# Biases carried by a free input feature, and input sums made ahead of the last stage

**Profiler page.** One profiled execution on the slowest core, in us unless ns is written; L12 is line 12 of the kernel. 1 busy time (PEld: TensorE's weight loads), 2 busy tenths in 40 slices (PEclk: granted clock), 3 DMA queues, 4 the chain that ended last, 5 costly groups with the idle time before them and its releaser, 6 DMA issues. The chain is left out here.

```text
span 757.5 us, 16495 instructions
## 1 busy us (share of the span) xinstructions
PE 702.4 (93%) x5389; PEld 601.7 (79%) x5389; DVE 530.4 (70%) x1214; ACT 416.6 (55%) x965; POOL 407.6 (54%) x442
## 2 busy tenths in 40 slices
PE   6898988987999999899999999999899979999995
PEld 3576655666998899799888878788788868999995
DVE  5789866789576948986659965154369964677686
ACT  4668766757748855993026545544236526444441
POOL 4003777647788778800237777720147878243442
PEclk9999997999999999999869999999999999999998
DMA  9602654302322271000057667630048875889997
GB/s 285 219 29 77 194 151 153 126 29 78 107 92 78 93 208 38 1 2 3 22 144 205 198 191 215 203 111 0 15 120 251 258 215 205 288 256 303 285 294 236
DMA packets 96894, 113.24 MB, mean 149 GB/s; under 512 B 8908, under 2 KB 87352, under 8 KB 96568
## 3 DMA queue, kind: packets, MB, share of 16 engines
q1 hardware_dynamic: 83000, 74.43, 34.2%
q0 software_dynamic: 13824, 37.91, 13.9%
HBM read 59.71 MB, written 52.59 MB: 148 GB/s over the span
## 5 line engine op out<-in xcount | busy, mean ns | idle before, releaser
L897 POOL DMA_INDIRECT ys<-xs x144 | 149.3, 1037 | 74.1 <-ACT xs L945 42.4
L755 POOL DMA_INDIRECT rows<-ring,place x128 | 125.2, 978 | 43.2 <-issue 41.0
L1802 PE MATMUL pYb<-we_sb,xsT 128*128 x576 | 146.0, 395 | 2.0 <-ACT xsT L945 1.0
L1802 PEld LDWEIGHTS pYb<-we_sb,xsT 128*128 128x128 f32 x576 | 104.8, 196 | 22.1 <-issue 9.8
L1623 PE MATMUL qb<-wq,qx 128*128 128x392 f32 x256 | 96.0, 524 | 11.0 <-DVE qkv L1206 11.0
L945 ACT ACTIVATE xs<-pYb,xs 128x256 f32<-128x256 f32 x144 | 60.4, 471 | 79.7 <-PE pYb L1802 79.7
L1623 PEld LDWEIGHTS qb<-wq,qx 128*128 128x128 f32 x256 | 49.1, 201 | 46.6 <-issue 14.5
L1412 DVE SCALAR_TENSOR_TENSOR Vr<-bank,twoI 128x512 f16<-128x512 f32 x123 | 74.8, 678 | 12.5 <-PE bank L1722 12.5
L945 ACT ACTIVATE xsT<-pYb 128x512 f32<-128x512 f32 x72 | 42.9, 597 | 53.3 <-PE pYb L1790 53.3
L929 POOL TENSOR_TENSOR xin<-xin,yin 128x1024 f32<-128x1024 f32 x16 | 38.6, 2413 | 61.6 <-DMA yin<-ys 61.5
L945 ACT ACTIVATE Xr<-bank 128x512 f16<-128x512 f32 x100 | 57.3, 612 | 9.9 <-PE bank L1735 7.6
(11 more groups left out here) (242 smaller groups left out, 1623.8 us busy)
## 6 DMA issues: line engine op xcount, KB each, us to landing
xs<-rows SPq DMA_DIRECT2D x144, 129.0 KB, 2.7
yin<-ys SPq DMA_DIRECT2D x32, 512.0 KB, 6.5
ring<-in_x SPq DMA_DIRECT2D x16, 512.0 KB, 8.7
xin<-in_x SPq DMA_DIRECT2D x16, 512.0 KB, 5.5
out<-obuf SPq DMA_DIRECT2D x16, 512.0 KB, 3.7
v_dram<-qkv SPq DMA_DIRECT2D x16, 256.0 KB, 2.6
GR<-v_dram SPq DMA_DIRECT2D x16, 256.0 KB
ys<-xs POOLq DMA_INDIRECT x144, 3.3
```

What stands on the lines that cost most here:

```text
L755: gp.indirect_dma_start(rows[r], bass.IndirectOffsetOnAxis(ap=place[:, q, r, t:t + 1], axis=0), ring[q % 3][:, t, columns(r)], None).then_ ...
L897: gp.indirect_dma_start(ys[r], bass.IndirectOffsetOnAxis(ap=xs[slot][:, t, id_of(r)].bitcast(I32), axis=0), xs[slot][:, t, x_of(r)], None) ...
L1802: ins = mm(pYs[n % 2][:, t], xsT[n % 2][:, t, c], we_sb[:, c, bass.ds(at, D)], start=(c == 0), stop=(c == DC - 1))
```

**Old kernel.**

- time, median of 3 (lowest to highest): 753.64 us (752.57 to 754.05)
- profiled execution: its time, its span: 759.23 us, 757.5 us
- TensorE busy, share of the span: 702.4 us, 93%
- VectorE busy: 530.4 us, 70%
- ScalarE busy: 416.6 us, 55%
- GpSimd busy: 407.6 us, 54%
- moved by DMA: 113.24 MB, mean 149 GB/s
- mean granted TensorE clock, of full speed: 0.97

**Computes.**

```python
xn = (x - mean) / sqrt(var + 1e-5)                 # over the 256 features
# branch 1: for each batch, a recursive least-squares memory over 2048 tokens, H = 128
Q, K, V = xn @ Wq.T + bq, xn @ Wk.T + bk, xn @ Wv.T + bv
for t: A -= outer(A u, A u) / (1 + u.A u);  M += outer(v, s * A u / (1 + u.A u));  o = M @ q
attn = o @ Wo.T + bo
# branch 2: 8 experts, the 2 best of softmax(xn @ Wg + bg), gates renormalised to sum 1
ffn = sum_e gate[e] * (We[e] @ xn + be[e])
out = x + attn + ffn
```

**Change tried.** The first feature's weight row is subtracted from all rows of `We`. Since the features of a token sum to zero, the product stays the same and the first feature no longer counts; it is set to 1 in the rows that go to the experts, and its weight row is replaced by `be + bo`. The subtraction and the sum run on VectorE before and inside the first gather of blocks, from a broadcast copy of the first row. The table of gates, its split, its masks, its transposes and the fourth projection matmul go.

The tiles of `x` in the last stage become five deep. Three of them are loaded early in the kernel and summed with the first experts' result by GpSimd after the first 40 pairs, so beside the panel update; the loads of the first experts' result of five chunks move ahead of the last stage as well. GpSimd's sum of a chunk is issued in four pieces. VectorE adds the projection and the ready sum first, and the second experts' result one chunk later; the last chunk is finished and stored in two halves. The transposes of the second factorization start two pairs later.

```diff
     FIRST_PAIRS = 40
     BIG = 8388608.0
     Y_PARTS = ((0, 10), (10, 21), (21, 32))
-    Y_AFTER = 24
+    Y_AFTER = (24, 26)
     V_AFTER = SLOTS
+    XIN = 5
+    EARLY = 3
 
     x_v = x.rearrange("b (k p) d -> k p b d", p=P)
     out_v = out.rearrange("b (k p) d -> k p b d", p=P)
...
                 psC = ps("psC", [P, RANKS, QT_TILES, E])
 
 
+            with ExitStack() as s2r:
+                first_row = sb_in(s2r)("first_row", [P, E * D])
             with ExitStack() as s2f:
...
                 sb = sb_in(s3b)
                 with ExitStack() as sw:
-                    xin = [sb_in(sw)(f"xin{i}", [P, B, D]) for i in range(2)]
+                    xin += [sb_in(sw)(f"xin{i}", [P, B, D]) for i in range(XIN - EARLY)]
                 work = sb("work", [P, BLK, BLK])
...
             for k in range(2 * QK):
                 sp.wait_ge(rows_out[k], 2 * SENT)
             sp.dma_start(wo_land[:], wo).then_inc(out_weights_loaded, 16)
-            for n in range(B * 3):
-                sp.dma_start(be_land[(E + 1) * n:(E + 1) * (n + 1), :], be_bo).then_inc(out_weights_loaded, 16)
+
+            def load_x_again(k):
+                sp.dma_start(xin[k % XIN][:], x_v[k]).then_inc(in_loaded[k % XIN], 16)
+
+            def load_y0(k):
+                if k >= 2:
+                    sp.wait_ge(in_summed, B * (k - 1))
+                sp.dma_start(yin0[k % 2][:], ys_v[0][k]).then_inc(in_loaded[k % XIN], 16)
+
+            for k in range(EARLY):
+                load_x_again(k)
             sp.wait_ge(tail_out, 16 * RANKS * E)
             sp.wait_ge(spare_out, 16 * RANKS)
             sp.wait_ge(table_ready, 1)
+            sp.wait_ge(product, max(product_at.at[s, HALVES, "F", 0] for s in range(NS)))
+            sp.dma_start(first_row[:], we[0:1, :].rearrange("a n -> (a n)").partition_broadcast(P)).then_inc(fold_loaded, 16)
+            sp.dma_start(be_land[0:1], be_bo[0:E, :].unsqueeze(0)).then_inc(fold_loaded, 16)
+            sp.dma_start(bo_land[0:1, :], be_bo[E:E + 1, :]).then_inc(fold_loaded, 16)
             sp.wait_ge(by_dve, dve_at.n)
             sp.wait_ge(by_act, act_at.n)
             for n in range(RANKS * PAIRS):
                 r, slot = n // PAIRS, n % SLOTS
+                if n == PAIRS + SLOTS:
+                    for s in range(SLOTS):
+                        sp.wait_ge(ys_sent[s], uses(s, PAIRS) * 32)
+                    load_y0(0)
+                    load_y0(1)
+                elif n == FIRST_PAIRS + SLOTS:
+                    for k in range(2, XIN):
+                        load_y0(k)
                 if n >= SLOTS:
                     sp.wait_ge(ys_sent[slot], n // SLOTS * 32)
...
                 if 0 <= k < K:
                     sp.dma_start(GR[:, grp(k), 0:P], v_dram[k]).then_inc(v_loaded, 16)
 
-            def load_first(k, par):
-                sp.dma_start(xin[par][:], x_v[k]).then_inc(in_loaded[par], 16)
-                sp.dma_start(yin0[par][:], ys_v[0][k]).then_inc(in_loaded[par], 16)
-
             def load_other(k, par):
                 sp.dma_start(yin1[par][:], ys_v[1][k]).then_inc(y1_loaded[par], 16)
 
...
                 sp.dma_start(out_v[k], obuf[par][:]).then_inc(out_stored[par], 16)
 
             sp.wait_ge(y_full, len(Y_PARTS) * NJ)
-            for s in range(SLOTS):
-                sp.wait_ge(ys_sent[s], uses(s, PAIRS) * 32)
-            load_first(0, 0)
-            load_first(1, 1)
+            for k in range(EARLY, XIN):
+                load_x_again(k)
             for s in range(SLOTS):
                 sp.wait_ge(ys_sent[s], uses(s) * 32)
             load_other(0, 0)
             load_other(1, 1)
-            for k in range(K):
+            for k in range(K - 1):
                 par = k % 2
                 store_out(k, par)
                 if k + 2 < K:
-                    load_first(k + 2, par)
                     load_other(k + 2, par)
-            for par in range(2):
-                sp.wait_ge(out_stored[par], 16 * (K // 2))
+                if k + XIN < K:
+                    load_x_again(k + XIN)
+                    load_y0(k + XIN)
+            for h in range(2):
+                tiles = slice(h * B // 2, (h + 1) * B // 2)
+                sp.wait_ge(out_ready, K + h)
+                sp.dma_start(out_v[K - 1][:, tiles], obuf[(K - 1) % 2][:, tiles]).then_inc(out_stored[(K - 1) % 2], 16)
+            sp.wait_ge(out_stored[0], 16 * (K // 2))
+            sp.wait_ge(out_stored[1], 16 * (K // 2 + 1))
 
 
...
                               token[:, quarter(q)].unsqueeze(2).broadcast_to([P, QT_TILES, 2])).then_inc(labelled, 1)
                 pool.wait_ge(weight_ready, q + 1)
                 gp.tensor_copy(rows_q[:, :, 1:D + 3:D + 1], weight[:, quarter(q), :]).then_inc(labelled, 1)
-                pool.wait_ge(labelled, 2 * q + 2)
+                pool.wait_ge(xT_full, 2 * QK * (q + 1))
+                gp.memset(rows_q[:, :, 2:3], 1.0).then_inc(labelled, 1)
+                pool.wait_ge(labelled, 3 * q + 3)
                 pool.wait_ge(place_ready, q + 1)
 
             def send(q, t):
...
                         ys[r], bass.IndirectOffsetOnAxis(ap=xs[slot][:, t, id_of(r)].bitcast(I32), axis=0),
                         xs[slot][:, t, x_of(r)], None).then_inc(ys_sent[slot], 16)
 
-            def stage_gates(k):
-                if not (isinstance(k, int) and k == 0):
-                    pool.wait_ge(gt_full, k)
-                gp.tensor_copy(gst[:, 0:GROWS].rearrange("p (b f) -> p b f", b=B),
-                                      g_parts[:, grp(k)].rearrange("p b a e -> p b (a e)")).then_inc(gates_staged, 1)
-
             st.done(gp.memset(upper[:], 1.0))
-            st.done(gp.memset(gst[:], 0.0))
             st.wait()
             gp.affine_select(out=upper[:], in_=upper[:], compare_op=ALU.is_ge, fill=0.0, base=0,
                                     pattern=[[1, P]], channel_multiplier=-1).then_inc(consts_ready, 1)
+
+            def add_in(k):
+                pool.wait_ge(in_loaded[k % XIN], 32 * (k // XIN + 1))
+                for b in range(B):
+                    gp.tensor_tensor(xin[k % XIN][:, b], xin[k % XIN][:, b], yin0[k % 2][:, b], ALU.add)\
+                        .then_inc(in_summed, 1)
 
             for j in range(NJ):
                 if j:
@@ -917,26 +907,10 @@
                     gp.tensor_copy(YT[par][:], ident[:].unsqueeze(1).broadcast_to([P, B, P])).then_inc(yt_blank, 1)
                     if j == 0:
                         gp.memset(LT[par][:], 0.0).then_inc(lt_blank, 1)
-                if j:
-                    pool.wait_ge(gates_split, 1)
-                    stage_gates(0)
                 for n in pairs_of(j):
                     send_back(n)
-
-
-            def add_in(k, par, i):
-                pool.wait_ge(in_loaded[par], i * 32 + 32)
-                gp.tensor_tensor(xin[par][:], xin[par][:], yin0[par][:], ALU.add).then_inc(in_summed, 1)
-
-            for k in range(K - 2):
-                par = k % 2
-                add_in(k, par, k // 2)
-                stage_gates(k + 1)
-                pool.wait_ge(gates_staged, k + 2)
-                pool.wait_ge(in_summed, k + 1)
-            stage_gates(K - 1)
-            for k in (K - 2, K - 1):
-                add_in(k, k % 2, K // 2 - 1)
+                for k in range(EARLY) if j == 0 else range(EARLY, K):
+                    add_in(k)
 
 
...
                     totals()
 
 
-            def split_gates():
-                dve.wait_ge(gates_ready, 1)
-                for k in range(2 * QK):
-                    dve.wait_ge(rows_out[k], 2 * SENT)
-                st.done(v.tensor_copy(g_parts[:, :, 0].bitcast(F32R), gates[:]))
-                st.wait()
-                v.tensor_tensor(g_parts[:, :, 1], gates[:], g_parts[:, :, 0], ALU.subtract)
-                v.tensor_copy(g_parts[:, :, 2], g_parts[:, :, 0]).then_inc(gates_split, 1)
-
             def split_out_weights():
-                dve.wait_ge(consts_ready, CONSTS - 1)
-                dve.wait_ge(out_weights_loaded, 16 * (3 * B + 1))
+                dve.wait_ge(out_weights_loaded, 16)
                 st.done(v.tensor_copy(wo_hi[:], wo_land[:]))
-                st.done(v.tensor_copy(be_hi[:], be_land[:]))
-                st.wait()
-                st.done(split_low(wo_lo[:], wo_land[:], wo_hi[:]))
-                st.done(v.tensor_tensor(be_lo[:], be_land[:], be_hi[:].bitcast(F32), ALU.subtract))
-                st.wait()
-                for b in range(B):
-
-                    st.done(v.tensor_scalar(be_land[:], be_lo[:], mask_lo[0:GROWS, b:b + 1], None, ALU.mult))
-                    st.wait()
-                    v.scalar_tensor_tensor(bebo4[:, b], be_hi[:].bitcast(F32), mask_hi[0:GROWS, b:b + 1], be_land[:],
-                                           ALU.mult, ALU.add).then_inc(be_ready, 1)
-                    dve.wait_ge(be_ready, b + 1)
+                st.wait()
+                split_low(wo_lo[:], wo_land[:], wo_hi[:]).then_inc(wo_ready, 1)
+
```

(163 more changed lines are left out.)

**Forecast.** It took TensorE to set the last stage's pace, with waits for loads and sums on top. Terms 13 + 1.5 - 2 - 3 were summed as about 10 to 11 us of gain: 742.5 us predicted, range 736 to 748.

**Effect.** The changed kernel takes 735.87 us (median of 4 runs, 734.63 to 736.89), against 753.82 us before (4 runs, 752.57 to 754.05).

What follows compares the result with a forecast made beforehand.

Steps and rivals of the forecast that it cites:

- Matmuls and gate transposes out of the projection: Last stage: four of sixteen projection matmuls and the gates' transpose go, 0.58 us a chunk; step becomes about 6.33 us.
- The waits for loads and sums go: Last stage: with sums made ahead, the wait for loads and GpSimd's sum behind them goes, about 5 us in all.
- The end: End of the last stage: the last projection and the store in halves give about 1.5 us more.
- The transfers give 3 us back: Last stage: eleven chunks still loading everything are paced nearer 6.9 us; early loads and buffers absorb half of 6 us.
- 2 us of loss ahead of the last stage: First gather and panel update: 1 us for the fold with its broadcast load, 1 us for GpSimd's early sums.
- 13 + 1.5 - 2 - 3: Whole kernel: 13 us from fourteen steps (7.26 to 6.33), 1.5 at the end, less 2 of loss and 3 for transfers.

**Why the prediction was right in direction and too small in size.**

**The main cause** is the last stage, which went from 120.3 to 104.6 us: 15.7 of the 18 us. Before, TensorE needed 6.91 us for a chunk and waited for loads and sums on top, 7.25 us on average; now a step takes TensorE's own 6.28 us (the first 6.59), and nothing is waited for but 1.4 us at the last chunk. Over the fourteen steps that is 8.8 us of work and 4.4 us of waits, and 2.5 us more came at the end. With the fourth projection matmul of each batch put back alone the last stage took 111.0 us, so these matmuls are worth 6.4 us of it. The fold had to come together with the other loads and sums: with the biases folded but the loads, the sums and the last store left as before, the last stage took 116.5 us. Only 3.8 us were kept, since one step of 12.6 us and some of 7 appeared.

**Matmuls and gate transposes out of the projection** (forecast: 0.58 us a chunk, a step of 6.33 us). Right: 6.28 us, all steps alike but the first, and with the fourth matmul back 6.73 us.

**The waits for loads and sums go** (forecast: 5 us over the stage). Right in size: 4.8 us stood above fourteen steps of 6.91 us before, in several steps of 7.2 to 8.6 us, and 0.3 us stands above the 6.28 now. But one thing I had not seen. VectorE works in order, and its addition for chunk 0 waits until the second experts' result has been loaded, which can start only after the last scatter. In the kernel before it stood there for 1.8 us. With the biases folded but loads and sums as before, the last stage began 7.0 us ahead of the last scatter's issue instead of 2.6, the wait was 7.2 us, and one step took 12.6 us. With everything changed and only VectorE's additions put back in the old order, the wait was 6.0 us, one step took 10.8 us, and the stage took 4.6 us more than in the changed kernel. So most of this wait is not among those that the change took from the kernel before: it comes with the earlier start of the stage, and the second sums a chunk later keep it off the path. Five buffers for x instead of three do nothing for the steps (88.2 us for fourteen in both) and bring 2.9 us at the end of the stage. The order of the additions and the five buffers explain 7.5, if they add up, of the 12 us between the kernel with only the biases folded and the changed kernel; the rest, with the sums in pieces and the loads still earlier among the candidates, was not tried by itself.

**The end** (forecast: 1.5 us from the last projection and the store in halves). It was 2.5 us: 18.8 to 16.3 us.

**The transfers give 3 us back** (forecast: eleven chunks paced nearer 6.9 us, since 2.10 MB in 6.33 us would need 331 GB/s and the engines were 97% busy at 293). This is a step that failed, and nothing came back. The DMA engines moved 329 to 334 GB/s over 20 us in the changed kernel, and 341 with three buffers for x instead of five. The 293 GB/s was not what the engines could do; by a count it was about what the kernel then asked for, since four tiles of 0.524 MB every 6.91 us are 303 GB/s. A share of 0.97 looked like a ceiling, and was none: it went to 1.05 with the rate. The kernel before shows it already, in shorter stretches (the last three numbers are the granted clock, the DMA share and GB/s):

```profile
655.00:660.00 5.00, 3.54 (x31) 3.34 (x31) 2.83 (x5) 1.50 (x4) 2.58 (x2) 1.00 1.07 375
675.00:685.00 10.00, 9.69 (x84) 9.27 (x83) 6.55 (x7) 4.33 (x9) 3.02 (x3) 1.00 1.06 351
```

The Trainium skill, "DMA: Bandwidth & Descriptors", Specifications, gives about 358 GB/s as the HBM limit for one core, half of what it gives for the stack that two cores share; by it 331 would have fitted. Over 20 us no run here went above 341, which does not test that limit; the 375 over 5 us stands above it.

**2 us of loss ahead of the last stage** (forecast: 1 for the fold and its broadcast load, 1 for GpSimd's early sums). This failed as well, as the sign of the sum shows: 18 us less 15.7 leaves about 2 us of gain, of medians and of single traces, so its size is rough. I had left out what goes with the table of gates in the second stage, though it is in the diff. From the stage's first step to the first gather it took 211.0 us before, 209.2 us after, and 211.2 us with the table's five GpSimd operations put back; with the table TensorE waited 1.7 to 1.8 us there behind ScalarE's copies, and without it 0.4 us behind VectorE. These are single traces: the changed kernel with three buffers for x, which makes no table, also took 211.3 us, at a granted clock of 0.79 from 160 to 180 us against 0.91 in the changed kernel. I had also put no price on the second transposes coming two pairs later. Put back after 24 pairs, TensorE waited 6.1 us for the factorization (3.5 us before the change), and the kernel took 740.9 us, 0.984 of the kernel before instead of 0.976. How much of that is the transposes is open: from the second half of the second gather to the last stage this kernel took 88.7 us, those with the later transposes 83.5 to 87.6 us. No cost of the fold is seen on the path. The timeline of VectorE and TensorE after, at the first gather (start us, us):

```profile
368.45 5.55 DVE L1420 TENSOR_TENSOR we_sb<-we_sb,first_row 128x2048 f32<-128x2048 f32 x2
368.48 4.90 PE L1847 MATMUL pP<-ident,GR 128*64 128x32 f32 x64 [0.65 <-DVE GR L1389]
...
374.64 2.27 DVE L1424 TENSOR_TENSOR we_sb<-be_land,bo_land 1x2048 f32<-1x2048 f32 x1
...
380.97 0.69 DVE L1434 COPY work<-pP 128x512 f32<-128x512 f32 x1 [4.06 <-PE pP L1847]
381.70 0.16 DVE L1441 RECIPROCAL RD<-work 128x1 f32<-128x1 f32 x1
```

The subtraction and the sum of the biases end at 376.9 us, and VectorE then waits 4.1 us for the rest of the gather; from the gather's start to the first elimination step it is 13.2 us, against 13.8 us before (373.18 to 386.98 us). What the early sums cost can't be read: from the first gather to the last stage the traces of kernels that share this code differ by several us.

The forecast's own terms, 13 + 1.5 - 2 - 3, add up to 9.5 us and not to the 10 to 11 that it gave, and its 742.5 us lay 11.1 us under the kernel before. Against 9.5 us, the 18 us are 8.5 more: 3 us of transfers that took nothing, about 4 for 2 us of loss that was about 2 us of gain, and 1.2 us more at the end and in the steps. That the time forecast was off by only 7 us owes something to the wrong sum.

**What to carry to other kernels.**

A DMA share near one can be what was asked for. Before it is taken as a ceiling, work out whether bytes per step over the step's time gives just the rate that is shown, and look for shorter stretches that ran higher. In a pipeline of engines that work in order, look at what stands behind each wait: an addition that can wait a chunk should not stand ahead of an operand that TensorE needs next. Work taken from the bounding engine counted in full here only when the waits beside it were kept off too, and an earlier start of a stage can bring a wait that was not there before; so the two belong in one change and in one forecast.

**What the runs showed of the hardware.**

TensorE's wait cost more than its length. With the biases folded but loads and sums as before, after 4.8 us of waiting the projection matmuls started 0.21 us apart instead of 0.12, and the granted clock from 645 to 651 us was 0.50, the 1.2 GHz level:

```profile
647.25 0.58 PE L1778 MATMUL pOut<-wo_hi,O_hi 128*128 128x256 f32 x1 [4.80 <-DVE O_lo L1114]
647.63 0.41 PE L1779 MATMUL pOut<-wo_lo,O_hi 128*128 128x256 f32 x1
647.84 0.41 PE L1780 MATMUL pOut<-wo_hi,O_lo 128*128 128x256 f32 x1
```

VectorE's product for the next chunk (`Vs`, 128x512, both inputs in SBUF) takes 0.68 us alone and up to 2.9 us when it begins beside GpSimd's whole sum of 2.4 us. Its largest group in the last stage, the kernel before first, then the changed one (count, busy us, mean ns, idle before):

```profile
L1556 DVE TENSOR_TENSOR Vs<-GR,SD 128x512 f32 x12 | 18.6, 1552 | 0.0
```

```profile
L1512 DVE TENSOR_TENSOR Vs<-GR,SD 128x512 f32<-128x512 f32 x15 | 12.5, 835 | 0.0
```

In four pieces, in the last stage of 0.98 us each on average, GpSimd's sum of a chunk takes longer in all (3.9 against 2.4 us), and VectorE's product takes 0.84 us on average, near the 0.68 us alone. The Trainium skill, "SBUF — State Buffer", section "SBUF: two separate sides", says that a VectorE instruction with two SBUF inputs and a GpSimd one that reads SBUF exclude each other for the whole instruction. These lengths agree with that, and the shorter holds with shorter pieces.
